# First twelve expert tiles listed from five pairs of sequences; the second table in pieces; a new final stage

### What does this kernel compute?

```python
# second attention, per sequence (K = ctx, Q = layernorm(x))
scores = jnp.einsum('btd,bsd->bts', K, K) * tril
x = x + Q + jnp.einsum('bts,bsd->btd', scores, Q)

# second expert network, on z = layernorm(x); 8 experts, top 2, hidden 1024
logits = jnp.einsum('btd,de->bte', z, Wg) + bg
top2_vals, top2_idx = jax.lax.top_k(logits, 2)
combine = one_hot(top2_idx) weighted by softmax(top2_vals)
h = gelu(z @ W1[e] + b1[e], exact)
y = h @ W2[e] + b2[e]
out = sum over e of combine[e] * y
x = x + layernorm(z + out, gamma, beta)
```

### What does the change do?

Twelve of the 32 full tiles are now listed from the counts of the first five pairs: `early_table` divides each expert's count by 256, and takes the first twelve whole tiles. `CUT` is 5 and `EARLY` is 12. Stage 4 begins on these while the entries of pairs 5 to 7 are still scattered; the logits and places of pair 7 are computed between the first products of tile 0. A second table, for what is left (20 full and 7 partial tiles), is computed in seven pieces, one after each of the first seven tiles. The list rows of an early tile are overwritten with empty entries once they are loaded. The 18 matmuls that compute nothing are gone. The partial tiles come after every third full tile from tile 13 on, in place of every fourth. x of pairs 4 to 7 stays on chip from stage 3 to stage 5, and beta is added to it there; eight sequences instead of ten are added in HBM, and nothing of x is loaded back. In stage 5 VectorE makes (z + out - mean) * gamma in one instruction per 256 columns, and ScalarE or VectorE scales it by 1/sqrt(variance).

```diff
         VISITS = FULL + PARTS
+        CUT, EARLY = 5, 12
+        LATE = FULL - EARLY
         ORDER = []
         for t in range(FULL):
             ORDER.append(t)
-            if t % 4 == 3 and t > 3:
-                ORDER.append(FULL + t // 4 - 1)
+            if t >= EARLY and (FULL - 1 - t) % 3 == 0 and (FULL - 1 - t) // 3 < PARTS:
+                ORDER.append(VISITS - 1 - (FULL - 1 - t) // 3)
...
+        def places(pe, j):
+            was = banks[7].take(v_r3, j, "place")
+            if was:
+                pe.wait_ge(*was)
+            pe.wait_ge(*v_r3.of(j, "before"))
+            if j == CUT - 1:
+                pe.matmul(banks[7].t[:, 32:40], ones[:, 0:128], before[j % 2][:, :, 4], start=True, stop=True)
+            pe.matmul(banks[7].t[:, 0:32], stri[:, :], firsts[j % 2][:, :, 1:5], start=True, stop=False)
+            pe.matmul(banks[7].t[:, 0:32], ones[:, 0:128], before[j % 2][:, :, 0:4], start=False, stop=True).then_inc(*pe_l1.up("r", j))
+
+        def count_all(pe):
+            was = banks[6].take(v_r3, "cnt")
+            pe.wait_ge(*was)
+            pe.matmul(banks[6].t[:, 0:8], ones[:, 0:128], before[(PAIRS - 1) % 2][:, :, 4], start=True, stop=True).then_inc(*pe_l1.up("n"))
...
+        def early_table(v):
+            lo_, hi_, own_, val_ = (t[:, 0:EARLY, :] for t in (lo, hi, own, val))
+            v.wait_ge(*v_r3.of("early count"))
...
+            decode(v, slice(0, EARLY), "early")
 
+        def count_left(v):
+            v.wait_ge(*v_r3.of(PAIRS - 1, "po"))
+            v.wait_ge(*pe_l1.of("n"))
+            v.tensor_copy(cn[:, 2, :], banks[6].t[:, 0:8]).then_inc(*v_r3.up("cnt"))
+            v.tensor_tensor(cn[:, 9, :], cn[:, 6, :], cn[:, 7, :], ALU.subtract).then_inc(*v_r3.up("early tiles of"))
+
+        def late_table(v, piece):
+            if piece == 0:
+                v.wait_ge(*v_r3.of("early tiles of"))
+                v.scalar_tensor_tensor(out=cn[:, 2, :], in0=cn[:, 9, :], scalar=-float(TS), in1=cn[:, 2, :], op0=ALU.mult, op1=ALU.add).then_inc(*v_r3.up("left"))
+                v.scalar_tensor_tensor(out=cn[:, 8, :], in0=cn[:, 9, :], scalar=float(TS), in1=cn[:, 5, :], op0=ALU.mult, op1=ALU.add).then_inc(*v_r3.up("left codes"))
...
+            elif piece == 3:
...
+                decode(v, slice(EARLY, FULL), "full")
+            elif piece == 4:
...
+                decode(v, slice(FULL, VISITS), "part")
...
+                if i == CUT - 1:
+                    early_table(v)
...
+            for i in range(CUT):
+                slots_out(g, i, 0)
                 if i == 0:
-                    rsqrt(of_x(3), "x", 3)
-                slots_out(i, 1)
+                    rsqrt(g, of_x(3), "x", 3)
+                slots_out(g, i, 1)
                 if at(i + 2) is not None:
-                    rsqrt(of_z(i + 2), "z", i + 2)
-                slots_out(i, 2)
-                slots_out(i, 3)
-
+                    rsqrt(g, of_z(i + 2), "z", i + 2)
+                slots_out(g, i, 2)
+                slots_out(g, i, 3)
...
+            for i in range(PAIRS - 1):
                 if at(i) is not None:
-                    sp.wait_ge(*v_l1.of("x3", 2 * i + 1))
-                    sp.dma_start(by_chunk(out[pair_rows(i), :]), x2[i % 4][:, :, :]).then_inc(*x3_st[i % 4].up(i, by=16))
+                    if i < ADDED:
+                        sp.wait_ge(*v_l1.of("x3", 2 * i + 1))
+                        sp.dma_start(by_chunk(out[pair_rows(i), :]), x2[i][:, :, :]).then_inc(*x3_st[i].up(i, by=16))
                     if i and at(i + 3) is not None:
                         ctxT_in(i + 3)
-                    sp.wait_ge(*a_l1.of("z", 2 * i + 1))
-                    for d_ in (dZ, dOUT):
-                        sp.dma_start(by_chunk(d_[pair_rows(i), :]), z3[i % 3][:, :, :]).then_inc(*z_st[i % 3].up(i, by=16))
+                    z_out(sp, i)
...
-            pe.wait_ge(*sx_st.all())
-            was = banks[7].take(pe_t, "x", 0)
-            if was:
-                pe.wait_ge(*was)
-            for _ in range(18):
-                pe.matmul(banks[7].t[:, 0:256], ones[:, 0:128], ones[:, :], start=True, stop=True)
             x_transposed(0)
-            for i, kind, half in UNITS:
+            logits(pe, PAIRS - 1)
+            up(0, 0)
+            x_transposed(1)
+            places(pe, PAIRS - 1)
+            count_all(pe)
+            for i, kind, half in UNITS[1:]:
...
             x_low(0)
+            add_bias(v, PAIRS - 1)
+            pick(v, PAIRS - 1)
+            slots(v, PAIRS - 1)
+            count_left(v)
...
+                    if i < 7:
+                        late_table(v, i)
...
-            a.wait_ge(*v_r3.of("full tiles"))
+            a.wait_ge(*w1_ld.all())
+            a.wait_ge(*v_r3.of("early tiles"))
             w_high(0)
             w_high(1)
+            gap_exp(a, PAIRS - 2)
+            z_normed(a, B - 2)
+            z_normed(a, B - 1)
+            z_copy(a, B - 2)
+            z_copy(a, B - 1)
             x_high(0)
+            gap_exp(a, PAIRS - 1)
+            for s in z_st:
+                a.wait_ge(*s.all())
...
-            for i in range(3):
-                gather(i)
+            slots_out(g, 5, 0)
+            slots_out(g, 5, 1)
+            rsqrt(g, of_z(7), "z", 7)
+            gather(0)
+            slots_out(g, 5, 2)
+            slots_out(g, 5, 3)
+            gather(1)
+            for c in range(4):
+                slots_out(g, 6, c)
+            gather(2)
+            for c in range(4):
+                slots_out(g, 7, c)
             for i in range(VISITS):
                 if i + 3 < VISITS:
                     gather(i + 3)
                 if i == 4:
                     g.wait_ge(*ln_ld.all())
-                if 0 <= i - 4 < B:
+                if 0 <= i - 4 < 2 * ADDED:
...
+            def clear(i):
+                r = sp.value_load(te[0:1, 1, ORDER[i]:ORDER[i] + 1], min_val=0, max_val=E1 * REG)
+                sp.wait_ge(*es_ld[i % 6].of(i))
+                sp.dma_start(dSL[bass.ds(r, TS), :].rearrange("(a b) e -> a (b e)", b=16),
+                             dSL[E1 * REG:E1 * REG + TS, :].rearrange("(a b) e -> a (b e)", b=16)).then_inc(*pd_st.up(i, by=16))
+
+            sp.wait_ge(*v_r3.of("early tiles"))
+            sp.wait_ge(*sx_st[0].all())
+            sp.wait_ge(*pad_st.all())
+            for j in range(CUT - 3, CUT):
+                sp.wait_ge(*z_st[j % 3].of(j))
+            for i in range(3):
+                entries(i)
+            biases(0)
+            second_w(0)
+            z_out(sp, PAIRS - 1)
+            for s in x3_st:
+                sp.wait_ge(*s.all())
+            for i in range(3, VISITS + 3):
...
-        ADDED = 2 * (PAIRS - 3)
-        BY_ACT = (3, 6)
-        fz_ld, fx_ld = ring("moe_loaded", B), ring("x3_loaded", 3)
-        out_ad, out_st = ring("out_added", 8), sig("out_stored")
+        un = M8.ring("un", PAIRS, [128, 4, D])
+        nc_ = M8.ring("nc", ADDED, [128, 4, D])
+        BY_ACT = (1, 3, 5)
...
+            def centre(j):
+                s = fsm[j]
+                if j in BY_ACT:
+                    v.wait_ge(*a_f.of("m", j))
+                    for c in range(4):
+                        ins = v.scalar_tensor_tensor(out=un[j][:, c, :], in0=zc[j][:, c, :], scalar=s[:, c, 11:12], in1=gam[:, :],
+                                                     op0=ALU.add, op1=ALU.mult)
+                else:
+                    for c in range(4):
+                        ins = v.scalar_tensor_tensor(out=un[j][:, c, :], in0=zc[j][:, c, :], scalar=s[:, c, 6:7], in1=gam[:, :],
+                                                     op0=ALU.subtract, op1=ALU.mult)
+                ins.then_inc(*v_f.up("u", j))
+
+            def result(j):
+                s = fsm[j]
+                v.wait_ge(*v_f.of("u", j))
+                v.wait_ge(*v_f.of("beta", j))
                 v.wait_ge(*g_f.of("r", j))
-                mean, sign = (s[:, :, 11:12], 1.0) if j in BY_ACT else (s[:, :, 6:7], -1.0)
-                v.scalar_tensor_tensor(out=s[:, :, 10:11], in0=mean, scalar=sign, in1=s[:, :, 8:9],
-                                       op0=ALU.mult, op1=ALU.mult).then_inc(*v_f.up("b", j))
-
-            def scale(b):
-                n = nc_[b // 2 % 4][:, chunks(b), :]
-                v.wait_ge(*a_f.of("n", b))
-                v.tensor_tensor(n, n, gam[:, :].unsqueeze(1).to_broadcast([128, 2, D]), ALU.mult).then_inc(*v_f.up("g", b))
-                if b >= ADDED:
-                    v.wait_ge(*v_f.of("g", b))
-                    v.wait_ge(*fx_ld[(b - ADDED) // 2].all())
-                    v.tensor_tensor(n, n, xc[(b - ADDED) // 2][:, chunks(b), :], ALU.add).then_inc(*v_f.up("y", b))
-
-            for j in range(PAIRS + 1):
-                if j < PAIRS:
-                    stats(j)
-                if j == 1:
-                    v.wait_ge(*ln_ld.all())
-                if j:
-                    scale(2 * j - 2)
-                    scale(2 * j - 1)
```

(214 more changed lines are left out.)

338 lines of the change are left out of this document (188 added, 150 removed).

### Where does the old version spend its time?

One profiled execution on the slowest core, in us unless ns is written; L12 is line 12 of the kernel. 1 busy time (PEld: TensorE's weight loads), 2 busy tenths in 40 slices (PEclk: granted clock), 3 DMA queues, 4 the chain that ended last, 5 costly groups with the idle time before them and its releaser, 6 DMA issues.

```text
span 1280.0 us, 24062 instructions
## 1 busy us (share of the span) xinstructions
PE 1120.1 (88%) x8316; PEld 1031.4 (81%) x8316; DVE 909.1 (71%) x1959; ACT 790.7 (62%) x1614; POOL 646.5 (51%) x583
## 2 busy tenths in 40 slices
PE   4689998898979999999998764999999999999950
PEld 2577887787768888888997653999999999999940
DVE  5787878677556666666567645787878788787857
ACT  3766656652236556656566531877878777787836
POOL 2444542343254556655546766255755645445336
PEclk8779999999889999999999876999999999999985
DMA  6553432311344687766658532567788875666649
GB/s 211 200 177 130 142 133 109 133 53 40 124 147 104 175 249 212 193 168 163 145 156 258 170 120 78 187 134 196 174 202 212 170 195 152 190 164 185 178 96 237
DMA packets 147496, 206.69 MB, mean 161 GB/s; under 512 B 29136, under 2 KB 121424, under 8 KB 140336
## 3 DMA queue, kind: packets, MB, share of 16 engines
q1 hardware_dynamic: 111792, 161.88, 38.0%
q0 software_dynamic: 35040, 42.75, 19.4%
q10 hardware_dynamic: 544, 0.52, 0.1%
HBM read 154.58 MB, written 50.53 MB: 160 GB/s over the span
## 4 chain that ended last, share of the span: by engine, by line
PE 70%; DVE 14%; ACT 5%; issue 4%; DMA 3%; POOL 3%; another core or an unknown queue 1%; SPq 0%; DVEq 0%; ACTq 0%; POOLq 0%
PE pb L2126 15%; PE quad L2107 15%; PE quad L1230 13%; PE pb L1245 7%; PE pb L354 4%; PE quad L300 4%; PE pb L368 2%; DVE Dm L529 2%; PE quad L2101 2%; PE quad L2079 1%; PE pb L265 1%; PE pb L1214 1%; ACT Dm L841 1%; DMA x<-dACC 1%
## 5 line engine op out<-in xcount | busy, mean ns | idle before, releaser
L2312 POOL DMA_INDIRECT dOUT<-y,es x71 | 120.4, 1696 | 192.1 <-DVE y L2214 174.9
L2126 PE MATMUL pb<-wh,hh 128*128 128x256 f32 x568 | 164.5, 290 | 1.1 <-DVE hl L2201 1.1
L2126 PE MATMUL pb<-wh,hl 128*128 128x256 f32 x568 | 160.7, 283 | 0.0
L2126 PE MATMUL pb<-wl,hh 128*128 128x256 f32 x568 | 160.6, 283 | 0.0
L1404 POOL DMA_INDIRECT dACC<-ye,idxJ x64 | 100.5, 1570 | 97.2 <-ACT xeh L1343 46.4
L2201 DVE TENSOR_TENSOR hl<-gl,hh 128x512 fp32r<-128x512 f32 (+1 forms) x156 | 99.3, 642 | 56.1 <-ACT hh L2282 49.2
L2277 ACT ACTIVATE gl<-quad,b1c 128x256 f32<-128x256 f32 (+1 forms) x312 | 124.2, 449 | 23.1 <-PE quad L2101 14.0
L2126 PEld LDWEIGHTS pb<-wh,hh 128*128 128x128 f32 x568 | 108.9, 192 | 1.3 <-DVE hl L2201 1.3
L2126 PEld LDWEIGHTS pb<-wl,hh 128*128 128x128 f32 x568 | 109.0, 192 | 0.0
L2126 PEld LDWEIGHTS pb<-wh,hl 128*128 128x128 f32 x568 | 108.8, 192 | 0.0
L2236 ACT CAST wh<-W 128x1024 fp32r x64 | 67.0, 1049 | 64.6 <-PE pb L2126 51.1
(11 more groups left out here) (317 smaller groups left out, 3377.9 us busy)
## 6 DMA issues: line engine op xcount, KB each, us to landing
w2r<-in_W SPq DMA_DIRECT2D x39, 1024.0 KB
MB<-dM SPq DMA_DIRECT2D x16, 1024.0 KB, 5.1
wraw<-in_Wg SPq DMA_DIRECT2D x16, 512.0 KB
wraw<-in_Wu SPq DMA_DIRECT2D x16, 512.0 KB
wraw<-in_Wd SPq DMA_DIRECT2D x16, 512.0 KB
W<-in_W SPq DMA_DIRECT2D x8, 1024.0 KB
w1p<-in_W SPq DMA_DIRECT2D x7, 1024.0 KB
b2c<-in_b SPq DMA_DIRECT2D x39, 128.0 KB
```

Source lines behind the costliest of these rows:

```text
L2126: ins = pe.matmul(bank.t[:, 0:256], a_[s][:, c, 128 * tt:128 * tt + 128], b_[n % 3][:, 256 * c:256 * c + 256], start=half == 0 and m == 0, ...
L2312: g.indirect_dma_start(out=dOUT[:, :], out_offset=bass.IndirectOffsetOnAxis(ap=es[i % 6][:, tt, 1:2].bitcast(U32), axis=0), in_=y1[i % 2][ ...
```

### How long did it take before?

| | |
|---|---|
| median of the runs | 1286.42 us |
| profiled execution: its time, its span | 1281.98 us, 1280.0 us |
| mean granted TensorE clock | 0.936 |
| PE, DVE, ACT, POOL busy over the span | 88%, 71%, 62%, 51% |

### What happened to the run time?

Run time went down by 1.7%.

The changed kernel takes 1261.95 us, the median of four runs (1259.69 to 1263.45). The kernel before, timed beside it, takes 1286.49 us. The ratio is 0.9833, with a 95% interval from 0.98 to 0.9867: faster by about 1.7%. The two medians lie 24.5 us apart. The profiled executions have spans of 1280.0 us before and 1260.5 us after, 19.5 us apart. In two later sessions with 13 and 17 runs the kernel before had a median of 1282.2 us, which puts the gain at 20 to 21 us rather than 24.5.

A forecast was written before the change was run, and what follows sets the result against it. The prediction took a chain of VectorE's table and GpSimd's scatters to bound the start of stage 4, then a full TensorE, and VectorE to pace stage 5: 1286.4 - 22 - 4 = 1260 us, range 1247 to 1276.

The forecast's parts named there:

- The start: Stage 3 to stage 4: first gather near 760 us, tile 0 at about 770 us, 30 us gained.
- The losses at the start: Start of stage 4: low clock 5 us, pair 7's places 1 to 2, table pieces 2; about 22 of 30 us remain.
- pair 7's places: Stage 4, between tile 0's products: computing pair 7's list positions there was to cost 1 to 2 us.
- the table's pieces: Stage 4: VectorE, 81% busy, also carries seven pieces of about 2 us each; 2 us lost.
- this term of 8.5 us: Start of stage 4: total deducted from the 30 us gain for low clock, pair 7's places and the table's pieces.
- The clock: Start of stage 4: low out of stage 3 (0.59 of full speed, 760 to 780 us), no warming matmuls; 5 us lost.
- The rival that the clock stays low for five tiles: Stage 4: half clock costs 12 us more per tile; with VectorE stalls, near 1305 us; slower by over 1%: chance 0.04.
- The rate of the matmuls: Stage 4: TensorE full, 24 matmuls taking 2.88 us as before the change; no gain counted.
- The sum: Whole kernel: 1286.4 less 22 us at stage 4's start and 4 us in stage 5, giving 1260 us.
- Stage 5: Last stage, paced by VectorE: its work hardly shrinks, loads of x and some ScalarE waits go; 4 us gained.
- the price of the new instructions: Stage 5, VectorE: 48 instructions of 256 columns replace gamma products, statistics and sums, estimated at 17 us.

### Why the forecast of 1260 us came out near, and which of its steps were wrong

**Main cause.** The kernel is faster mainly because the first product of stage 4 starts 31.1 us sooner (768.88 in place of 799.99 us), and TensorE is full in this stage once its first tiles are through. More than half of these 31.1 us was lost again right behind the start. Of the whole gain of about 21 us, the overlap gives 12 to 13, the places of the tensors in SBUF 6, and stage 5 2 to 3. With the overlap undone and all else kept, the kernel took 1273.8 us in place of 1262.0 (12 us by the medians, 13 by the ratios to the kernel before). With only the places changed the kernel before went from 1282.2 to 1276.6 us, and with the new stage 5 as well to 1273.5 us.

**The start: right.** The forecast read that the wait from the logits of pair 7 (the last eighth of the tokens) to the first product was one chain of table and scatters, and that tile 0 could begin near 770 us, 30 us sooner. It began at 768.9, after a gather at 759.6 where "near 760" was forecast.

**The losses at the start: mis-sized by more than half.** The forecast took 5 us for the low clock, 1 to 2 for pair 7's places (the list positions of its entries, computed between the first products) and 2 for the table's pieces, 8.5 in all. Against the kernel with only the places of the tensors in SBUF changed, the first product starts 27.8 us sooner, and stage 4 is 19 us longer from there to the last tile's gelu (437 us against 418). These two traces leave 8.8 us, where the medians of the overlap say 12 to 13. Of the 19 us, 13.5 lie between the two halves of tile 0: from 773.3 to 787.2, where 0.4 are needed. There VectorE stood still for 14.6 us, though the logits that it needed had been there since 769.1. The first product's last matmuls came late by 1.6, and the half clock cost 2.3, once. The rest, some 1.6 us, is in small waits. The step that failed is this term of 8.5 us: it has nothing for a stall between the first products, which alone cost 13.5. In that stretch GpSimd issued 22 indirect DMAs in one run, from 753.59 to 782.95 us.

**The clock: wrong place, too large.** The forecast took 5 us because the clock comes out of stage 3 low and the matmuls that compute nothing are gone. But the first product, right behind the transposes and logits, had the full clock. The clock fell behind it, while TensorE waited in the stall. The windows show it (us; PE, PEld, DVE, ACT, POOL busy; clock; DMA share; GB/s):

```profile
770.00:775.00 5.00, 2.48 (x18) 1.97 (x16) 0.00 (x0) 0.00 (x0) 3.78 (x5) 1.00 0.66 140
775.00:780.00 5.00, 1.31 (x3) 0.55 (x3) 0.00 (x0) 0.00 (x0) 3.78 (x5) 0.50 0.53 195
780.00:785.00 5.00, 0.00 (x0) 0.00 (x0) 1.93 (x17) 0.78 (x2) 2.35 (x3) 0.50 0.27 72
```

The granted clock is 1.00 for the first product and 0.50 (1.2 GHz of 2.4) while TensorE idles behind it. It costs one group of 24 matmuls, 5.16 us in place of 2.83. The Trainium skill, TensorE: Matmul & The Clock Gate, section What's actually happening, describes two rates set by how busy TensorE was; the trace agrees. With the overlap undone the first product did start at half clock, 5.46 us for its 24 matmuls. The rival that the clock stays low for five tiles did not come true: from 795 us it is 1.00.

**The table's pieces: nearly free.** From 812 to 900 us VectorE is busy for 79.9 us of 88 instead of 70.2, and TensorE for 87.7 instead of 88.0.

**The rate of the matmuls: missed.** The forecast took the 2.88 us for 24 matmuls, as before the change, as given. The change moved the tensors of stage 4 in SBUF, and at the same full clock the groups took 2.83 us. With these places and nothing else changed the kernel gained 5.6 us. This hid about half of the 10.5 us by which the losses at the start were too small.

**The sum: near in part by luck.** The forecast was a gain of 26 us from 1286.4, and the measured one is 20 to 21 us. Two things brought the time itself so near. The 5.6 us of faster matmuls, which were not forecast, made up for half of the missing loss. And the starting point was high: in 30 later runs the kernel before had a median of 1282.2 us, 4 us lower.

**Stage 5: right in kind, too large.** The forecast was 4 us. The part behind the last tile's gelu became 2.1 us shorter in the traces, and timed alone stage 5 gave 3 us. The step that failed is the price of the new instructions. The 48 of them were estimated at 17 us, 354 ns each, near half of the 687 ns of an old product of 512 columns. Measured, a scalar_tensor_tensor of 256 columns takes 479 ns, and as they overlap, the 48 keep VectorE busy for 19.9 us, 415 ns each. What was saved in loads of x and in waits for ScalarE was partly spent there.

**What stays open.** The cause of the stall is not shown. Without the stores of pair 7's z VectorE's waits were 13.3 us in place of 14.6, and with the second weights of the first two tiles loaded some 6 and 17 us sooner the wait was 14.6, so neither is the cause by itself. In these two and in the changed kernel it ended 2 to 3 us after GpSimd's run of indirect DMAs, and with 20 of the scatters spread over the first eight tiles it was gone (waits of 2.1 and 1.8 us, both for TensorE). That is one arrangement and one trace. A long run is not enough by itself: with the overlap undone it had 28 DMAs, and TensorE's first product ran through beside it, while SyncE crept; and with only the tensors' places changed VectorE worked at its usual pace beside 16 in a row. Whether the number of DMAs, their being scatters, or what else is in flight decides was not tried.

### What carries over to other kernels?

When work is started early beside the tail of another stage, price the start by what the engines share, not by each one's own list: the early start of 31 us kept only 12 to 13, since a stall of 13.5 us stood behind its first product. Where other engines stall beside a long run of GpSimd's indirect DMAs, try it broken up and moved to where the next stage has slack: here the stall was then gone from the trace, with 9 us between the medians, which the runs do not settle. When a change also moves tensors in SBUF, measure the new places alone: here they were worth a quarter of the whole gain and would have been put down to the overlap.

### What did the runs show of the hardware?

- Matmuls of 128x256 in fp32r started 120.0 ns apart with one placement of the SBUF tensors and about 118 ns apart with another, at full granted clock in both. All seven kernels with the new placement have the second value.
- While GpSimd issued one indirect DMA each 1.27 us without pause, SyncE's register instructions took up to 0.71 us and TensorE's transposes came in steps of 0.7 us or twice that. The slow stretch ended 2.1 to 2.7 us after the run did, in three kernels. Such a run did not always slow TensorE or VectorE: beside one of 28 DMAs 24 matmuls took 5.46 us, their pace at half clock.
- VectorE's scalar_tensor_tensor on 128x256 fp32 in SBUF took 479 ns, its tensor_tensor on 128x512 687 ns. Instructions overlap: 48 of the first kept it busy for 19.9 us (415 ns each), 16 of the second for 10.7 us (669 ns each), so two of the first cost 24% more than one of the second.
